# Cross-attention and quantised feed-forward on eight cores: first weight loads and last store issued by ScalarE, first context columns rounded by VectorE, nine warm-up matmuls

## The diff under test

The three loads of Wk are issued by ScalarE ahead of its table load, while SyncE issues the context. VectorE instead of ScalarE rounds the first 512 context columns of blocks 0 and 1. The store of the last tile's second side is issued by ScalarE, with a semaphore of its own. The warm-up has nine matmuls instead of eleven.

```diff
-WARM_UP = 11
+WARM_UP = 9
+        def last_store(side):
+            part = slice(side * D // SIDES, (side + 1) * D // SIDES)
+            return out[tile_rows(LAST), part], relaid_last[side * LR:(side + 1) * LR, 0:D // SIDES]
         @block.sync
             for k in range(KC):
-                sp.dma_start(w_raw["K"][:, k, :], weights_d["K"][k * 128:(k + 1) * 128, :]).then_inc(wk_in[k], 16)
                 if k in HALVED:
...
-                for side in range(SIDES):
-                    part = slice(side * D // SIDES, (side + 1) * D // SIDES)
-                    sp.dma_start(out[tile_rows(i), part], relaid_last[side * LR:(side + 1) * LR, 0:D // SIDES]).then_inc(y_stored, 16)
-            sp.wait_ge(y_stored, 16 * (TILES + SIDES - 1))
+                sp.dma_start(*last_store(0)).then_inc(y_stored, 16)
+            sp.wait_ge(y_stored, 16 * TILES)
         @block.scalar
+            for k in range(KC):
+                act.dma_start(w_raw["K"][:, k, :], weights_d["K"][k * 128:(k + 1) * 128, :]).then_inc(wk_in[k], 16)
             nc.scalar.preload_act_table_set("natural_log_exp_and_others")
...
                 if k in HALVED:
-                    act.wait_ge(kv_first_in[k], 16)
-                    nc.scalar.activation(kv_hi[:, k, 0:CA], kv_raw[:, k, 0:CA], ACT.Copy).then_inc(kv_first_hi_done, 1)
                     act.wait_ge(kv_in[k], 16)
...
+            act.wait_ge(y_done, TILES)
+            act.dma_start(*last_store(1)).then_inc(last_side_stored, 16)
+            act.wait_ge(last_side_stored, 16)
         @block.vector
             for k in range(KC):
+                if k in HALVED:
+                    dve.wait_ge(kv_first_in[k], 16)
+                    nc.vector.tensor_copy(kv_hi[:, k, 0:CA], kv_raw[:, k, 0:CA]).then_inc(kv_first_hi_done, 1)
                 dve.wait_ge(wk_hi_done, k + 1)
...
+                if k in HALVED:
+                    dve.wait_ge(kv_first_hi_done, k + 1)
                 dve.wait_ge(kv_hi_done, k + 1)
```

More of the change, by code:

```diff
@@ L518, in build_program @@
         y_stored = sem("y_stored")
+        last_side_stored = sem("last_side_stored")
         block = ctx.enter_context(nc.Block())
```

## What the kernel has to compute

```python
x = x + attention(layernorm(x), ctx)          # x (16, 224, 512), ctx (16, 750, 384), 4 heads of 128
#   q = ln(x) @ Wq.T;  k = ctx @ Wk.T;  v = ctx @ Wv.T
#   softmax(q k^T * 128**-0.5) v @ Wo.T + bo
x = x + ffn(layernorm(x))
#   bitlinear(a, w) = act_quant(a) @ weight_quant(w).T     (int8 rows, ternary weights)
#   g = bitlinear(x, w_gate); u = bitlinear(x, w_up); bitlinear(relu(g)**2 * u, w_down)
```

## Baseline

| | before |
|---|---|
| time, median of 3 runs | 176.43 us (176.35 to 176.94) |
| span of the profiled execution, slowest core | 170.5 us (cores: 169.1 to 170.5 us) |
| TensorE busy | 161.4 us, 95% |
| VectorE busy | 134.3 us, 79% |
| ScalarE busy | 130.8 us, 77% |
| chain that ended last | TensorE 74%, VectorE 13%, ScalarE 7%, issue 3% |

### One profiled run, no edit

The page is one execution under the profiler, slowest core; times in us unless marked ns, Lnnn a source line. Parts: engine busy times, 40 slices in busy tenths (PEclk is TensorE's granted clock), DMA queues, the critical chain, the costliest instruction groups (busy, mean ns, idle before and its releaser), DMA issues.

```text
span 170.5 us, 2656 instructions; the slowest of 8 cores (169.1 to 170.5 us)
## 1 busy us (share of the span) xinstructions
PE 161.4 (95%) x997; PEld 123.6 (72%) x997; DVE 134.3 (79%) x262; ACT 130.8 (77%) x193; POOL 4.8 (3%) x9
## 2 busy tenths in 40 slices
PE   6999999989999999999999999789899999999991
PEld 2788888969988999989788779588774344444460
DVE  1562999668999895958599668999889899999931
ACT  4563977889999699999876878697996979998210
POOL 1000000000220000000000001300000000000000
PEclk9999999999999999999999999999999999999998
DMA  5899999996000028982019993000300220273532
GB/s 136 232 297 285 348 338 336 315 243 205 0 0 0 0 73 331 298 270 82 0 21 359 308 292 115 0 0 2 112 0 0 69 42 2 51 153 64 101 127 92
DMA packets 13820, 24.30 MB, mean 143 GB/s; under 512 B 7296, under 2 KB 7936, under 8 KB 12272
## 3 DMA queue, kind: packets, MB, share of 16 engines
q1 hardware_dynamic: 13808, 24.13, 47.6%
HBM read 20.72 MB, written 0.92 MB: 127 GB/s over the span
## 4 chain that ended last, share of the span: by engine, by line
PE 74%; DVE 13%; ACT 7%; issue 3%; DVEq 0%
PE slot L1072 20%; PE slot L1245 6%; PE slot L1214 4%; PE slot L1203 3%; PE slot L1222 3%; PE slot L1342 3%; PE slot L1204 3%; PE slot L1209 3%; PE slot L1122 2%; PE slot L1226 2%; PE slot L1223 2%; PE slot L1192 2%; PE slot L1197 2%; PE slot L1193 2%; PE slot L1262 2%
## 5 line engine op out<-in xcount | busy, mean ns | idle before, releaser
L711 ACT ACTIVATE unused<-arrived 128x2048 int8<-128x2048 f32 x12 | 22.9, 1910 | 0.7 <-DMA arrived<-in_wffn 0.7
L1245 PE MATMUL slot<-gate_cut,xqT 128*128 128x512 bf16 x48 | 18.2, 380 | 0.5 <-DVE h L940 0.3
L1245 PE MATMUL slot<-up_cut,xqT 128*128 128x512 bf16 x48 | 18.2, 379 | 0.0
L1051 DVE TENSOR_TENSOR turned_lo<-slot,turned_hi 125x672 fp32r<-125x672 f32 (+1 forms) x20 | 15.5, 802 | 1.8 <-ACT turned_hi L795 1.7
L790 ACT ACTIVATE probs<-slot,negmax 112x750 f32<-112x750 f32 x16 | 14.1, 883 | 3.2 <-DVE negmax L1038 3.1
L1038 DVE TENSOR_REDUCE negmax<-slot 112x1 f32<-112x750 f32 x16 | 14.5, 927 | 1.0 <-PE slot L1209 0.7
L795 ACT ACTIVATE turned_hi<-slot 125x672 fp32r<-125x672 f32 (+1 forms) x20 | 13.2, 698 | 1.6 <-PE slot L1214 1.3
L1203 PE MATMUL slot<-k_lo,q_hi 128*112 128x512 f32 (+1 forms) x32 | 11.2, 349 | 1.9 <-DVE c_lo L1051 1.1
L1222 PE MATMUL slot<-turned_hi,v_lo 125*128 125x224 f32 x48 | 11.4, 280 | 1.2 <-ACT turned_hi L795 1.2
L1072 PE MATMUL slot<-wV_hi,kv_lo 128*125 128x512 f32 x30 | 12.0, 400 | 0.0
L1214 PE MATMUL slot<-ident,probs 112*125 112x112 f32 x96 | 11.9, 272 | 0.0
(11 more groups left out here) (155 smaller groups left out, 424.2 us busy)
## 6 DMA issues: line engine op xcount, KB each, us to landing
arrived<-in_wffn SPq DMA_DIRECT2D x12, 1024.0 KB, 10.4
kv_raw<-in_kvT SPq DMA_DIRECT2D x4, 375.0 KB, 9.3
wQ_raw<-in_wqT SPq DMA_DIRECT2D x1, 1024.0 KB, 12.1
wO_raw<-in_woT SPq DMA_DIRECT2D x1, 1024.0 KB, 14.5
xln<-in_x SPq DMA_DIRECT2D x2, 448.0 KB, 10.9
x<-in_x SPq DMA_DIRECT2D x2, 448.0 KB, 15.1
wK_raw<-in_wkT SPq DMA_DIRECT2D x3, 256.0 KB, 5.1
wV_raw<-in_wvT SPq DMA_DIRECT2D x3, 256.0 KB, 7.8
```

Source lines behind the costliest of these rows:

```text
L711: nc.scalar.activation(unused[:], arrived[:, p, :], ACT.Abs, accum_out=sums[:, m, p:p + 1])\
L1051: ins = nc.vector.tensor_tensor(lo, src, hi.bitcast(fp32), ALU.subtract)
L1245: last = nc.tensor.matmul(u[:, n * BANK:n * BANK + D], xqT[:, k, tile_rows(b)], side(m, k, a[0]), start=k == 0, stop=k == KD - 1)
```

## Forecast, written ahead of the run

TensorE was taken as bound at the start by its warm-up, then by itself. 0.45 us at the start plus 0.5 us at the end gave 0.95 us off 176.43 us: 175.5 us, range 174.9 to 176.4 us.

## Timing with the edit

Run time went up by 1.3%.

| | before | after |
|---|---|---|
| time, median of 4 runs | 176.57 us (176.35 to 176.94) | 178.97 us (178.50 to 180.12) |
| ratio, 95% interval | | 1.0133 (1.0103 to 1.0164) |
| profiled execution: its time, slowest core's span | its time is not in the records; 170.5 us | 178.50 us; 176.6 us |
| spans of the eight cores | 169.1 to 170.5 us | 172.4 to 176.6 us |

The account below looks back on a forecast made before the run.

Parts of the forecast that it names:

- 0.45 us at the start: Start of TensorE's work: two warm-up matmuls fewer free 0.82 us, of which about half, 0.45 us, is kept.
- 0.5 us at the end: Last two stores, 1.15 us together on SyncE: issued side by side, the later starts 0.57 us sooner, counted as 0.5 us.
- The step that failed: First loads: columns issued at 0.74 instead of 1.20 us, weights and columns ready near 4.9 us, not holding TensorE.
- The rival: Start: a gap makes the rate rise late, first two groups cost 2.8 us, 178.7 us; chance of slower 0.10.
- The warm-up and the rate: First real matmuls: if the rate rises at a fixed time near 5.6 us, those moved ahead of it run slow.
- I carry this through to the end: After the start TensorE has hardly a gap for long, so the 0.45 us gained there reaches the kernel's end.

Follow-up runs that it names:

- second comparison: The changed kernel and the kernel before, both unaltered, run again in one session on another chip: 175.04 us beside 172.55 us, ratio 1.0142.

## Review

### Why the prediction was wrong

The prediction was 175.5 us, faster by 0.95 us: 0.45 us at the start and 0.5 us at the end. Measured was 178.97 us against 176.57 us, slower by 1.3%, and 1.4% in a second comparison on another chip.

**The main cause.** The loads of Wk, issued by ScalarE on a queue of their own beside SyncE's, land late together with the first context columns on about half of the cores. Behind the shortened warm-up TensorE then stands idle, and on some of these cores its first real matmuls run at half rate. Put back alone on SyncE, the rest of the change kept, the loads gave 0.9991 (0.9953 to 1.0029) of the time before. Moved alone, they gave 1.0259 (1.0196 to 1.0322). In the changed kernel's trace they took up to 5.62 us from issue to landing, TensorE was idle from 5.07 to 7.07 us on the slowest core, and the granted clock there was 0.50 (1.2 GHz) from 8 to 11 us; the first two groups of eight matmuls took 2.23 and 2.37 us instead of 1.38 and 1.37 us.

**How much is the rate.** With thirteen warm-up matmuls instead of nine, and the loads as late, the ratio was 1.0039 (1.0013 to 1.0065), against 1.0142 (1.0076 to 1.0207) with nine: about 1% of the 1.4%, though the two were measured on different chips. A single trace says the same: of two cores whose first real matmul started at 7.35 and 7.21 us, the one whose clock stayed at 1.00 ended at 170.4 us and the one whose clock fell to 0.50 from 8 to 11 us at 173.1 us. The half rate came in two forms. On the slowest core the clock had risen at 4.5 us and fell at 7.9 us. On two others it rose only at 10.04 and 9.68 us, and the first group took 3.05 and 2.91 us. The Trainium skill, page "TensorE: Matmul & The Clock Gate", Part 1 on the HAM clock gate, says that the array's clock is half unless recent work has released it, and falls back after idling. The traces agree, with 0.50 behind two idle microseconds, but the length of the wait alone doesn't tell which core is hit: one kept its clock after waiting 1.8 us, another lost it after 2.3 us, and with the loads moved alone one ran its first group in 2.89 us after waiting 0.57 us.

**The step that failed.** The prediction said that weights and columns "should be ready near 4.9 us although the two transfers share the DMA engines; that alone doesn't hold TensorE". It took the earlier issue of the columns, 0.74 us instead of 1.20 us, for an earlier landing. It came out on no core. On four cores both were rounded by 5.4 to 5.6 us, hardly earlier than on the same cores before (5.4 to 5.8 us); on the other four by 6.4 to 7.0 us, and the slowest core counts. It isn't that the two later weight blocks are queued right behind the first: with only the first block on ScalarE the ratio was still 1.0184 (1.0103 to 1.0266). The Trainium skill, page "DMA: Bandwidth & Descriptors", section "Issuing engines are not separate DMA queues", says that transfers issued by several engines run on the same 16 DMA engines, and that this saves only the issue. The runs agree that nothing was gained beyond it, and show that something can be lost: with only the first block on ScalarE, the last 7 of its 144 packets came up to 1.4 us after the others on one core.

**The rival was named and given too small a chance.** The way to slower in the prediction was this one: a gap after the shorter warm-up or a later weight load, the rate rising late, the first two groups at half rate, 178.7 us. Measured was 178.97 us. The kind is right; that the size fits is in part luck, since the rival put the whole loss on the rate and nothing on the late start, and with thirteen warm-up matmuls, where the rate was kept, the kernel still took 0.4% more than before. It had a chance of 0.10. The row that should have raised it was the prediction's own: on the core read, the data had been ready 0.3 us ahead of real work (rounded at 5.28 us, first real matmul at 5.63 us). The change took away 0.8 us of warm-up that covered this, at the moment when it made the arrival less certain. Only one core of eight had been read; on the others the columns were rounded as late as 5.85 us.

**The warm-up and the rate.** The prediction let the rate rise at a fixed time near 5.6 us and kept 0.45 us of 0.82 us. The time isn't fixed: before, the clock's first entry lies between 5.5 and 7.5 us on the eight cores, and the first group takes 1.4 to 2.0 us. The size was right all the same, where the data come in time: with the loads put back on SyncE the third group of matmuls ended 0.43 us earlier, in the mean of the cores, than before (10.19 against 10.62 us).

**The stores.** Predicted 0.5 us; the span ends 2.68 instead of 3.08 us after VectorE's last instruction, 0.4 us. Right in kind and nearly in size.

**"I carry this through to the end" was too simple.** With the loads put back, 0.43 us at the start and 0.4 us at the end should give 0.8 us. In the profiled executions the median span of the cores agrees, 168.95 us against 169.75 us. But over all executions of that comparison it is 169.15 us against 169.65 us, 0.5 us, and the time, which the slowest core sets, is 172.23 us against 172.47 us. In the two traces the slowest core, at 170.3 and at 170.5 us, is the one that a collision near 106 us hits, told below. Whether this takes the gain away in the other executions isn't shown.

**The 0.81 clock** of the first comparison (16 to 34 us, 100 to 108 us, all cores) is not what made the kernel slower: in the second comparison, on another chip, neither kernel's trace showed it, both were 4 us faster, and the ratio was the same. The Trainium skill, page "TensorE: Matmul & The Clock Gate", Part 1, describes a peak-current limit at 13/16 of the clock when three or more cores of a die run dense matmuls; 0.81 fits, but in the traces of the later runs eight busy cores didn't bring it about. That the timed runs of the kernel before in the first comparison had it too follows only from their times, 6 us above the span of its trace instead of 1.9 us.

### What to carry to other kernels

A warm-up ahead of the first data is insurance against their spread as well as a way to full rate: its length has to be set by the latest arrival over all cores, not by the typical one (with late data the ratio was 1.0142 with nine matmuls and 1.0039 with thirteen). An earlier issue is not an earlier landing; splitting the first loads over two issuing engines has to be judged on every core's landing times. Before two traces are subtracted, compare time minus span and granted clock in both.

### What the runs showed of the hardware

When two engines issued the first loads, one core of each pair of neighbours (0/1, 2/3, 4/5, 6/7) had its first real matmul 0.9 to 2.2 us after the other in three traces: cores 1, 3, 4 and 6 in the first of the changed kernel, 1, 2, 5 and 7 in the second, 0, 2, 4 and 7 with one block alone. With thirteen warm-up matmuls the first weights were 0.7 to 1.7 us later on one core of each pair. It isn't so in every trace: with the loads moved alone two pairs differ by 1.0 and 1.3 us and two by at most 0.3 us. With a single issuing engine the difference within a pair was at most 0.9 us, and mostly under 0.5 us.

Which core it is can be told from the timestamps of the trace files. In the five traces with two issuing engines one core of each pair has its first instruction at about 12 us, the other 0.4 to 17 ms later. In all 20 pairs it is the core at 12 us that got its first data later (in one pair by 0.02 us only); with a single engine it is so in 9 of 12 pairs. If these timestamps have one origin for the pair, the late core is the one that started first. No run shows that, or why it should matter.

The printed granted clock doesn't show every slow stretch. The warm-up matmuls come 0.43 us apart at a granted 1.00, and groups of 2.89 and 1.91 us on one core stand at 1.00 too: the trace has no entry of the clock before 10.86 us there. The spacing of the matmuls shows the rate.

Two small instructions of VectorE can take 1.2 us instead of 0.16 us when GpSimd works. Timeline of core 6 of the changed kernel, measured again on another chip:

```profile
105.47 2.52 POOL L674 TENSOR_TENSOR x<-x,bias 112x512 f32<-112x512 f32 x2 [57.80 <-DMA x<-in_x]
105.59 1.17 DVE L859 TENSOR_TENSOR newt<-rstd 112x2 f32<-112x2 f32 x1 [0.39 <-ACT rstd L740]
...
106.80 1.20 DVE L860 TENSOR_TENSOR newt<-newt,minus_half_var 112x2 f32<-112x2 f32 x1
...
108.64 0.46 PE L1214 MATMUL slot<-k_lo,q_hi 128*112 128x512 f32 x1 [1.12 <-DVE c_lo L1062]
```

And core 2, where GpSimd's addition comes behind them:

```profile
107.34 0.16 DVE L859 TENSOR_TENSOR newt<-rstd 112x2 f32<-112x2 f32 x1 [0.39 <-ACT rstd L740]
...
107.54 0.16 DVE L860 TENSOR_TENSOR newt<-newt,minus_half_var 112x2 f32<-112x2 f32 x1
...
108.41 2.55 POOL L674 TENSOR_TENSOR x<-x,bias 112x512 f32<-112x512 f32 x2 [58.98 <-DMA x<-in_x]
```

TensorE waits 1.1 us for it on core 6 and not at all on core 2. So core 2, which was 1.75 us behind core 6 until then (107.34 against 105.59 us), ends nearly level with it (170.4 and 170.1 us). The Trainium skill, page "SBUF — State Buffer", section "Who interferes with whom", says that a VectorE instruction with two SBUF inputs and a GpSimd instruction that reads SBUF lock each other out until the first is done. The durations agree: 1.17 and 1.20 us, where GpSimd's two additions take 2.52 us. The collision hits some cores in both kernels (core 3 in the trace of before, the slowest; core 2 with the loads put back, the slowest), and GpSimd's addition starts when a load of x has landed. No run took it away, so what its removal would bring wasn't tried.
